# A deformable-convolution, attention and expert kernel on one core: two of the 36 samples taken from image rows instead of one

**Profile.** The page is one execution under the profiler, slowest core; times in us unless marked ns, Lnnn a source line. Parts: engine busy times, 40 slices in busy tenths (PEclk is TensorE's granted clock), DMA queues, the critical chain, the costliest instruction groups (busy, mean ns, idle before and its releaser), DMA issues.

```text
span 8857.8 us, 85702 instructions
## 1 busy us (share of the span) xinstructions
PE 5277.1 (60%) x24752; PEld 3410.2 (38%) x24752; DVE 5563.7 (63%) x12091; ACT 2767.1 (31%) x6449; POOL 6548.8 (74%) x6898
## 2 busy tenths in 40 slices
PE   4456575555755577555665567654757556564566
PEld 2234353333533344333443334432444334342345
DVE  4666666666666666666576656765666666665555
ACT  2223232323323233322333233332323233332233
POOL 6777777777777777777777777777777777777771
PEclk7678787777877788777887788877878778777778
DMA  7332323232332323332232323332232323222220
GB/s 106 73 74 70 74 70 78 66 75 69 72 75 69 76 66 74 76 73 71 70 77 69 74 68 73 74 76 69 67 80 68 77 65 68 71 66 65 62 65 15
DMA packets 851881, 625.60 MB, mean 71 GB/s; under 512 B 551018, under 2 KB 734562, under 8 KB 851472
## 3 DMA queue, kind: packets, MB, share of 16 engines
q0 software_dynamic: 221200, 452.62, 19.3%
q1 hardware_dynamic: 629600, 167.72, 11.0%
q10 hardware_dynamic: 672, 0.24, 0.0%
HBM read 549.46 MB, written 70.57 MB: 70 GB/s over the span
## 4 chain that ended last, share of the span: by engine, by line
POOL 54%; issue 20%; PE 12%; DVE 6%; DMA 4%; ACT 1%; SPq 1%; POOLq 0%; DVEq 0%; another core or an unknown queue 0%; ACTq 0%
POOL ring L707 54%; DMA ring<-column_table,idx_r 3%; PE bank L1508 3%; PE bank L1544 2%; DVE y L1042 2%; PE bank L1517 1%; PE bank L1684 1%; PE bank L1432 1%; PE bank L1596 1%; PE bank L1661 1%; DVE ring L1032 1%; SPq L523 0%; DMA tokens<-z 0%; DMA tin<-tokens 0%; SPq L493 0%
## 5 line engine op out<-in xcount | busy, mean ns | idle before, releaser
L707 POOL DMA_INDIRECT ring<-column_table,idx_r x6860 | 6525.3, 951 | 2129.0 <-issue 2054.8
L1032 DVE TENSOR_TENSOR ring<-ring,bank 128x4608 f32<-128x4608 f32 x196 | 970.1, 4950 | 1003.7 <-POOLq L718 1002.6
L1042 DVE TENSOR_REDUCE y<-ring 128x128 f32<-128x4608 f32 x196 | 1571.4, 8017 | 16.8 <-remote 14.4
L1489 PE MATMUL bank<-ident,xn 112*128 112x112 f32 x224 | 54.9, 400 | 1701.6 <-DVE xn L968 1701.6
L1508 PE MATMUL bank<-kT,qT 128*112 128x448 f32 (+3 forms) x1792 | 826.2, 553 | 157.8 <-DVE arena L1144 150.7
L1544 PEld LDWEIGHTS bank<-v,pT 112*112 112x112 f32 x6496 | 814.5, 180 | 253.2 <-issue 184.0
L1544 PE MATMUL bank<-v,pT 112*112 112x128 f32 x6496 | 848.3, 277 | 48.0 <-DVE pT L1177 48.0
L1144 DVE TENSOR_SCALAR_CACHE_REDUCE arena<-bank 112x448 f32<-112x448 f32 x672 | 416.2, 624 | 524.3 <-PE bank L1508 495.6
L1517 PE MATMUL bank<-ident,arena 112*112 112x112 f32 x3248 | 496.1, 273 | 400.4 <-ACT arena L828 400.3
L1489 PEld LDWEIGHTS bank<-ident,xn 112*128 112x128 f32 x224 | 37.1, 217 | 1710.9 <-issue 1710.9
L1432 PE MATMUL bank<-xflat,stripes 116*128 116x448 f32 (+1 forms) x1120 | 591.5, 654 | 111.1 <-ACT xflat L790 110.9
(11 more groups left out here) (179 smaller groups left out, 7311.4 us busy)
## 6 DMA issues: line engine op xcount, KB each, us to landing
ring<-column_table,idx_r POOLq DMA_INDIRECT x6860
xflat<-dense_rows SPq DMA_DIRECT2D x56, 406.0 KB
column_table<-proj SPq DMA_DIRECT2D x196, 112.0 KB
corner_weight<-wts_s SPq DMA_DIRECT2D x56, 252.0 KB
wts_r<-corner_weight SPq DMA_DIRECT2D x196, 72.0 KB
hT<-dense_rows SPq DMA_DIRECT2D x224, 56.0 KB
tin<-tokens SPq DMA_DIRECT2D x56, 224.0 KB, 2.9
out<-xn SPq DMA_DIRECT2D x56, 224.0 KB
```

Of the source, the lines that this page charges most:

```text
L707: pool.indirect_dma_start(ring[:, r, e * CORNERS:(e + 1) * CORNERS, :].rearrange("p s c -> p (s c)"), None, source, bass.IndirectOffsetOnA ...
L1032: dve.tensor_tensor(corners, corners, wts_p.unsqueeze(2).broadcast_to([128, GP * CORNERS, CG]), ALU.mult)\
L1042: dve.tensor_reduce(y[:, k % BLK % 2].rearrange("p (g c) -> p g c", g=G), ring[:, bass.ds(t % RING, 1)].rearrange("p o (g e) c -> p (o g) ...
```

**Old kernel.**

| | before |
|---|---|
| time, median of 3 (lowest to highest) | 8871.0 us (8864.8 to 8882.6) |
| the profiled execution: time, span | 8859.6 us, 8857.8 us |
| GpSimd busy | 6548.8 us (74%) |
| VectorE busy | 5563.7 us (63%) |
| TensorE matmul busy, granted clock | 5277.1 us (60%), 0.781 |
| ScalarE busy | 2767.1 us (31%) |
| DMA of the gathers, of the other transfers | 19.3%, 11.0% of 16 engines' span |

**Computes.**

```python
y0 = jnp.floor(iy)
wx1 = ix - x0
wy1 = iy - y0
def corner(yf, xf, wgt):
    valid = (yf >= 0) & (yf < H) & (xf >= 0) & (xf < W)
    idx = jnp.clip(yf, 0, H - 1).astype(jnp.int32) * W + jnp.clip(xf, 0, W - 1).astype(jnp.int32)
    v = jax.vmap(lambda im, i: im[i])(img, idx)
    return v * (wgt * valid)[..., None]
return corner(y0, x0, (1 - wy1) * (1 - wx1)) + corner(y0, x0 + 1, (1 - wy1) * wx1) \
    + corner(y0 + 1, x0, wy1 * (1 - wx1)) + corner(y0 + 1, x0 + 1, wy1 * wx1)
...
samp = samp.reshape(N, GROUP, H, W, P, Cg)
y = jnp.einsum('nghwpc,nhwgp->nhwgc', samp, mask_sm).reshape(N, H, W, C)
y = y @ w_out + b_out
...
x = x + gamma1 * layer_norm(y, ln1_g, ln1_b)
```

**Modification.** Two samples of 36 are computed from the image rows (`DENSE = 2`) and 34 are gathered (`FETCHED = 34`). The dense work of a chunk has ten stages (five for each sample) in place of five: two ahead of the attention's layer norm transposes, and two in each of the four blocks of queries; none is left behind the blocks. The places of both samples (`set_places`) are set on VectorE before the ring product of the attention. The normed tokens are transposed into bank 5 in place of bank 0, which the dense sum uses. The ring slot holds 34 samples in place of 36, so that product and sum run over 34; the sum of the last group (seven samples) is an instruction of its own. A second row tile and weight tile are loaded by DMA for each chunk. The diff leaves out `dense_rows` (the same instructions over twice as many elements), the DMA access patterns that gain a dimension, and semaphore counts that are multiplied by `DENSE`.

```diff
@@ -45,13 +45,17 @@
 WTS_BANK = 2
 EXPERT_BANKS = (4, 5, 6)
 MAGIC = 1597463007.0 - 2.0 ** 22 - 2.0 ** 30
-FETCHED = GP - 1
+DENSE = 2
+FETCHED = GP - DENSE
+XN_BANK = 5
 DY = 4
 VALID = DY - 1
 NB = (POS + 2 * VALID - 1) // (2 * VALID)
 STRIPES = (POS + VALID - 1) // VALID
 APART = 2.5
 ROWS_KEPT = 2 + DY
+EARLY = 2
+STAGES = DENSE * (NB // 2)
 
 
 class Steps:
...
@@ -151,16 +155,20 @@
         dcol = sb("dcol", [128, NB + 2])
         w_out4 = sb("w_out4", [128, C])
         stripes = sb("stripes", [2 * PAD, NB, DY * CG])
-        drow = sb("drow", [TT, ROWS_KEPT, NT])
-        dtmp = sb("dtmp", [TT, 4, NT])
-        dint = sb("dint", [TT, NT], I32)
+        drow = sb("drow", [TT, DENSE, ROWS_KEPT, NT])
+        dtmp = sb("dtmp", [TT, 4, DENSE, NT])
+        dint = sb("dint", [TT, DENSE, NT], I32)
         part = sb("part", [128, 2, CH])
-        column_row, stripe_row, place, row_wts = xflat[0:2 * PAD, 0], xflat[0:2 * PAD, 1], hT[0:2 * PAD, 1], hT[:, 0]
+        rows_b = sb("rows_b", [2 * PAD, 2, CH])
+        wts_b = sb("wts_b", [128, CH])
+        rows = (xflat[0:2 * PAD], rows_b[:, :, :])
+        place = (hT[0:2 * PAD, 1], rows_b[:, 0])
+        row_wts = (hT[:, 0], wts_b[:, :])
         hats2 = xflat[0:2 * PAD].rearrange("p a n -> p (a n)")
         hat = (xflat[0:2 * PAD, 0], xflat[0:2 * PAD, 1])
 
 
-        ring = sb("ring", [128, RING, GP * CORNERS, CG])
+        ring = sb("ring", [128, RING, FETCHED * CORNERS, CG])
         x0 = ring[0:TT].rearrange("p r e c -> p (r e c)")[:, 0:NJ * NT * C]\
             .rearrange("p (j t c) -> p j t c", j=NJ, c=C)
         proj0 = ring[0:TT].rearrange("p r e c -> p (r e c)")[:, NJ * NT * C:2 * NJ * NT * C]\
...
@@ -527,7 +536,7 @@
             def load_rows(i, j, gd, fronts):
 
                 p, f = fronts_done(fronts)
-                sp.wait_ge(d_kept, FIRST + gd)
+                sp.wait_ge(d_kept, FIRST + DENSE * gd)
                 sp.sem_inc(passed, 1)
                 sp.wait_ge(f_logits, FIRST + p * (2 * NJ) + f)
                 sp.sem_inc(passed, 1)
@@ -535,11 +544,13 @@
                 sp.sem_inc(passed, 1)
                 sp.wait_ge(d_rows_out, gd * 16 + 16)
                 sp.sem_inc(passed, 1)
-                sp.dma_start(xflat[0:2 * PAD].rearrange("p a n -> p (a n)"),
-                             row_d[gd, 0:2].rearrange("a n -> (a n)").partition_broadcast(2 * PAD)).then_inc(d_rows_in, 16)
-                for dy in range(DY):
-                    sp.dma_start(row_wts[dy * CG:(dy + 1) * CG], row_d[gd, 2 + dy].partition_broadcast(CG))\
+                for k in range(DENSE):
+                    sp.dma_start(rows[k].rearrange("p a n -> p (a n)"),
+                                 row_d[gd, k, 0:2].rearrange("a n -> (a n)").partition_broadcast(2 * PAD))\
                         .then_inc(d_rows_in, 16)
+                    for dy in range(DY):
+                        sp.dma_start(row_wts[k][dy * CG:(dy + 1) * CG], row_d[gd, k, 2 + dy].partition_broadcast(CG))\
+                            .then_inc(d_rows_in, 16)
 
             def dense(now):
                 load_rows(*dense_chunk(*now), (0, LEAD))
@@ -779,26 +790,29 @@
 
             def hats(gd, stage):
 
-                ks = (2 * stage, 2 * stage + 1)
-                for k in ks:
+                sample, pair = stage // (NB // 2), stage % (NB // 2)
+                if pair == 0:
+                    act.wait_ge(d_placed, FIRST + DENSE * gd + sample + 1)
+                for k in (2 * pair, 2 * pair + 1):
                     if stage:
-                        act.wait_ge(d_summed, FIRST + gd * NB + k - 1)
-                    else:
-                        act.wait_ge(d_placed, FIRST + gd + 1)
-                    act.activation(hat[k % 2], place, ACT.Abs, bias=dcol[0:2 * PAD, k:k + 1]).then_inc(d_distance, 1)
-                act.wait_ge(d_distance, FIRST + gd * NB + 2 * stage + 2)
+                        act.wait_ge(d_summed, FIRST + (DENSE * gd + sample) * NB + k - 1)
+                    act.activation(hat[k % 2], place[sample], ACT.Abs, bias=dcol[0:2 * PAD, k:k + 1]).then_inc(d_distance, 1)
+                act.wait_ge(d_distance, FIRST + DENSE * gd * NB + 2 * stage + 2)
                 act.activation(hats2, hats2, ACT.Relu, bias=dcol[0:2 * PAD, NB:NB + 1], scale=-1.0)\
                     .then_inc(d_hat_made, 1)
 
             def dense(now):
-                for stage in range(NB // 2):
+                for stage in range(STAGES):
                     hats(dense_chunk(*now)[2], stage)
 
             def attention(i, j, h, s, fronts, first, second, now):
                 g = i * NJ + j
                 gd = dense_chunk(*now)[2] if now else 0
+                if now:
+                    for stage in range(EARLY):
+                        hats(gd, stage)
                 act.wait_ge(xn_turned, FIRST + g + 1)
-                act.activation(xnT[:, :], bank[0][:, 0:CH], ACT.Copy).then_inc(xnT_kept, 1)
+                act.activation(xnT[:, :], bank[XN_BANK][:, 0:CH], ACT.Copy).then_inc(xnT_kept, 1)
                 act.wait_ge(qkv_made, FIRST + g * 3 + 1)
                 act.activation(qT[:, :], bank[1][:, 0:CH], ACT.Copy, scale=float(C) ** -0.5).then_inc(qkv_kept, 1)
                 act.wait_ge(qkv_made, FIRST + g * 3 + 2)
@@ -816,7 +830,7 @@
                 for q in range(NT):
                     u0, e0, qg = units(i, j, q), units_of(0, i, j, q), g * NT + q
                     if now:
-                        hats(gd, q)
+                        hats(gd, EARLY + 2 * q)
                     act.wait_ge(max_made, FIRST + qg + 1)
                     act.wait_ge(s_copied, FIRST + units_below(i, j, q) + j)
                     if q >= 2:
@@ -840,10 +854,10 @@
                                            bank[6][0:TT, 0:n].rearrange("p (t k) -> p t k", k=TT), ACT.Copy).then_inc(pT_kept[0], 1)
                         if c + 2 <= j:
                             exponentials(c + 2)
+                        if now and c == j // 2:
+                            hats(gd, EARLY + 2 * q + 1)
                     if q == 1 and second:
                         tile(*second)
-                if now:
-                    hats(gd, NT)
 
             def keep_turned(i, c):
                 act.wait_ge(f_turned, FIRST + i * NJ + c + 1)
...
@@ -1030,7 +1044,8 @@
                 dve.wait_ge(wts_kept, FIRST + t + 1)
                 corners = ring[:, bass.ds(r, 1)].rearrange("p o e c -> p (o e) c")
                 dve.tensor_tensor(
-                    corners, corners, wts_p.unsqueeze(2).broadcast_to([128, GP * CORNERS, CG]), ALU.mult)\
+                    corners, corners,
+                    wts_p[:, 0:FETCHED * CORNERS].unsqueeze(2).broadcast_to([128, FETCHED * CORNERS, CG]), ALU.mult)\
                     .then_inc(weighted, 1)
 
             def sum_up(p, n, k):
@@ -1039,12 +1054,17 @@
                 dve.wait_ge(weighted, FIRST + t + 1)
                 dve.sem_inc(dve_passed, 1)
                 step.restart()
+                products = ring[:, bass.ds(t % RING, 1)].rearrange("p o e c -> p (o e) c")
+                whole = (G - 1) * P9 * CORNERS
+                step.did(dve.tensor_reduce(
+                    y[:, k % BLK % 2, 0:(G - 1) * CG].rearrange("p (g c) -> p g c", g=G - 1),
+                    products[:, 0:whole].rearrange("p (g e) c -> p g c e", g=G - 1), AX.X, ALU.add))
                 dve.tensor_reduce(
-                    y[:, k % BLK % 2].rearrange("p (g c) -> p g c", g=G),
-                    ring[:, bass.ds(t % RING, 1)].rearrange("p o (g e) c -> p (o g) c e", g=G), AX.X, ALU.add)\
+                    y[:, k % BLK % 2, (G - 1) * CG:], products[:, whole:].rearrange("p e c -> p c e"), AX.X, ALU.add)\
                     .then_inc(y_made, 1)
                 if follows(k):
                     keep_z(p * SLOTS2 + n, k - 1)
+                step.wait()
                 dve.wait_ge(y_made, FIRST + t + 1)
                 dve.sem_inc(ring_free, 1)
 
@@ -1100,27 +1120,40 @@
 
             def set_places(gd):
 
-                dve.wait_ge(d_rows_in, (gd + 1) * (16 * (1 + DY)))
-                step.did(dve.tensor_scalar(column_row, column_row, dcol[0:2 * PAD, NB + 1:NB + 2], 1.0, ALU.subtract, ALU.min))
-                step.wait()
-                dve.scalar_tensor_tensor(place, column_row, -1.0, stripe_row, ALU.max, ALU.add).then_inc(d_placed, 1)
-
-            def keep_part(p, f):
+                dve.wait_ge(d_rows_in, (gd + 1) * (16 * DENSE * (1 + DY)))
+                for k in range(DENSE):
+                    step.did(dve.tensor_scalar(rows[k][:, 0], rows[k][:, 0], dcol[0:2 * PAD, NB + 1:NB + 2], 1.0,
+                                               ALU.subtract, ALU.min))
+                step.wait()
+                for k in range(DENSE):
+                    dve.scalar_tensor_tensor(place[k], rows[k][:, 0], -1.0, rows[k][:, 1], ALU.max, ALU.add)\
+                        .then_inc(d_placed, 1)
+
+            def keep_part(p, f, sample):
 
```

(94 more changed lines are left out.)

**Outcome.** Change in run time: -0.58%.

The change made the kernel 0.6% faster, by far less than forecast: 8817.9 us (median of 9, 8804.3 to 8844.3) against 8872.0 us (median of 10, 8864.8 to 8882.6), a ratio of 0.9942 with a 95% interval of 0.9930 to 0.9953. That is a gain of 54 us; 241 us were forecast. The profiled execution took 8812.9 us, its span is 8811.1 us.

What follows compares the result with a forecast made beforehand. GpSimd's gathers, at 1.251 us each, were taken to bound the kernel: 8871 us, less 245 us for one gather fewer in each of 196 tiles, plus 5 us for lag and tail, gave 8631 us, range 8605 to 8720 us.

Steps and rivals of the forecast that it cites:

- The gathers bound the kernel, and one fewer is worth 245 us: On GpSimd: gathers at 1.251 us each, issued without a pause, set the end; one fewer for each of 196 tiles saves 245 us.
- Product and sum give back 141 us: On VectorE: running over 34 samples in place of 36 gives back 2/36 of 2541.5 us, 141 us or 2.5 us a chunk.
- Three more stages between start and end of an attention make it 11 us longer: In each attention: three added dense stages of 3.7 us on ScalarE and TensorE, one after the other, add 11 us.
- The two early stages fall into TensorE's wait for the normed tokens and cost nothing: On TensorE, ahead of the attention: two added stages fit into a wait of 30 us a chunk, at no cost.
- The added work is five dense stages a chunk: On ScalarE and TensorE: five stages added a chunk, each two Abs, a Relu and two matmuls in sequence, 3.7 us.
- The start and the tail add 5 us: Over the whole run: 5 us added to the forecast time for lag and for the tail.
- The slack left is 5 us a chunk, and four ring slots smooth the last chunks of an image: VectorE's wait for gathered tiles: 17.9 - 4.4 + 2.5 - 11 = 5 us a chunk remains; ring slots smooth last chunks' smaller slack.
- the 17.9 us: On VectorE: its wait for gathered tiles before the change, 1002.6 us, taken for each of 56 chunks as slack.
- The way to the other side: All five stages stretch each chunk, plus 1 us handing over each: 20.8 us exceeds 17.9 us slack, 9033 us; slower: chance 0.07.

**Why the prediction was right about the direction and wrong about the size.**

8631 us were forecast, with a range up to 8720 us, and 8817.9 us were measured. What the kernel gains and loses, in one place: dropping one of 35 gathers a tile is worth 230 us (with that alone, and one sample left out, the kernel took 8636.2 us against 8865.9 us), and computing that sample from image rows costs 177 us of it. The largest part of the 177 us, and the main cause of the missed forecast, are the sample's row transfers, 92 us (without them the kernel took 8714.5 us, still 84 us above the forecast); 58 of these are the store of 2688 four-byte elements a chunk (without the store alone 8755.8 us). The other 85 us are a remainder: the added stages, at the start (24 us in time, measured with the transfers in place) and in the attentions, and the earlier place at which VectorE waits for the rows. Both parts act in one way: they make the engines' in-order programs longer than the gathers at most places. VectorE's wait for gathered tiles fell from 1002.6 to 88.2 us, and GpSimd, which had waited 1.2 us for ring loads, waited 184.6 us.

- *The gathers bound the kernel, and one fewer is worth 245 us.* Right in mechanism, and nearly in size: 230 us measured. In the changed kernel the tile period fell by 1.19 us and not by 1.25 us.
- *Product and sum give back 141 us.* Nearly right: product 970.1 to 917.3 us, sum 1571.4 us to 1191.5 us plus the second instruction's 196 x 1.68 us, together 103 us less.
- *Three more stages between start and end of an attention make it 11 us longer, 8.5 us with the smaller product and sum.* Right on the mean of the 56 attentions, 8.3 us, and not in each: the two shortest attentions of an image became 13 us longer, the four longest 5 to 7 us. That the mean fits so well is partly luck.
- *The two early stages fall into TensorE's wait for the normed tokens and cost nothing.* Nearly right for TensorE: the transposes start 0.8 us behind the tokens where they started 0.15 us behind them. But it hangs on the places being set first; with them behind the ring product the transposes start 4.8 us behind, and the kernel took 8923.1 us.
- *The added work is five dense stages a chunk.* This is the step that failed. The sum of the added terms held only what ScalarE and TensorE compute. It put two things at nothing without a reason. One is the transfers, a row store twice as large and five more loads a chunk: without them the kernel took 92 us less. The other is VectorE's new place of waiting for them: the places were now asked for ahead of the ring product and the layer norm, which had covered the landing. VectorE waited 236.7 us for rows where it had waited 22.6 us, 142 us of it at the first chunks of seven images, and with the added transfers gone it still waited 92.6 us. Its program between the attentions grew by 263 us where nothing was forecast; 69 us of growth there show even with one gather fewer and no second sample. Setting the places behind the ring product instead cut the wait to 152.4 us and made the attentions 206 us longer, so with the early stages ahead of the transposes the landing could not be covered that way. The Trainium skill, in "DMA: Bandwidth & Descriptors", section "Rules for kernel authors", says that a strided last dimension lowers to one descriptor per element; the traces agree: without 56 stores of 2688 elements 150528 packets fewer were moved.
- *The start and the tail add 5 us.* Wrong. At the start two dense blocks run with nothing beside them, and each got a second pass of five stages that took 21 and 24 us. VectorE's program up to the first attention grew by 87 us. With one sample in those two blocks the kernel took 8795.3 us, so their second passes are worth 24 us in time, about half of the 47 us by which VectorE's program at the start became shorter.
- *The slack left is 5 us a chunk, and four ring slots smooth the last chunks of an image.* Wrong in amount and too simple. In amount: the forecast let VectorE's program grow by 8.5 us a chunk, 476 us, and it grew by 868 us, while the slack, after the 233 us that the shorter gathers take of it, was 1002.6 - 233 = 770 us. So 98 us of the 186 us that the changed kernel gave back (233 us, less the 47 us by which its span fell) are programs longer than all the slack there was; the other 88 us are the wait that VectorE still had, slack that lay where it could not be used. In shape: the 17.9 us were a mean. Before, VectorE waited 1 us in the first chunk of an image, 27 to 37 us in the second to fourth, and 13, 7 and 4 us in the last three. In the change the product behind three of the eight longest attentions began 98 to 103 us after its tile was gathered, and there GpSimd stalled for 22 to 26 us: the ring was used up. Behind the other five the lag was 62 to 75 us and nothing stalled. With the row transfers gone the three lags are 83 us and the stalls 5 to 6 us.
- *The way to the other side: all five stages stretch the chunk and each costs 1 us of handing over, 20.8 us a chunk and 9033 us.* It had the better form, time as the program without the wait, and too large a price: the program grew by 868 us or 15.5 us a chunk, start included.

What stays open: how the 85 us that are neither store nor loads divide between the start, the attentions and the place of waiting. No run left out both the transfers and the start's second sample. Whether the rows' loads cost through their bytes or through their place at the end of the queue was not tried either.

**What to carry to other kernels.**

When work is moved from the engine that sets the pace to engines with idle time, list everything that comes with it (the stores, the loads and the place in each in-order program where their landing is awaited) and set that against the slack where it falls, not against its mean: here 1002.6 us of idle time were nearly all gone after 233 us less of gathers and 868 us of longer program. A wait of the old bottleneck that appears after a change may be back-pressure only: with the load that GpSimd waited for issued ahead of the stores, the gather began 3 us after the load, and the time changed by nothing that can be told. When a wait moves in an in-order program, look for its worst case and not its mean: here most of it lay in one chunk of seven, where other loads stood ahead in the queue. A transposing store of single values is dear for its size here: 10.5 KB more a chunk cost 58 us over 56 chunks.

**What the runs showed of the hardware.**

The cost of the small-element store was not where I looked for DMA cost. The gathers, which run on another queue, kept their 952 ns; the load issued next on the store's own queue took 5.98 us to issue behind 5376 elements and 1.86 us behind 2688 (1.97 us in the kernel before), and over the run the issues of the index loads took 361 us against 157 us. The hold is not tied to the ring load: with that load issued ahead of the store (8806.5 us, not to be told from the change), the output store that then came next took 147 us over the run in place of 21 us. So in these runs the store of small elements held up the next issue on its queue, whichever it was. What that costs in time depends on who waits: sparing the ring load changed nothing, and with the store halved VectorE's wait for the row loads, at the end of the queue, fell from 236.7 to 158.1 us and the kernel by 58 us.
